# Third graph stage of a GNN kernel sums rows already multiplied with a 64 column weight

### Which function is being tuned?

```python
def gcn_conv(x, edge_index, W, b):           # W: 128 x 64
    dinv = rsqrt(deg)                         # with self-loops
    norm = dinv[src] * dinv[dst]
    h = x @ W
    agg = segment_sum(h[src] * norm[:, None], dst, num_segments=n)
    return agg + b
h = relu(gcn_conv(x, edge_index, W_conv, b_conv))
y = h @ W_lin + b_lin                         # W_lin: 64 x 128
x = layernorm(x + y)
...
```

### Which lines change?

Stage 1 (the second) now goes on after its normalisation: TensorE transposes the new rows (`normed`), ScalarE copies them, TensorE multiplies them with `wc` (`narrowed`), and VectorE scales the 64 columns by `dinv`. Their three bf16 parts are laid into two tiles: the first two side by side as one 128 column tile, the third with 64 columns of zeros. Stage 2 makes two products a block from them, and `turned` multiplies with `twice`, two 64x64 identities stacked, which adds the halves. Turns of stage 1 stand 8 beats apart, not 4. The third scatter list is divided 152, 80, 152, 152 over stages 1 to 4. One semaphore replaces seven in a path that these inputs do not take.

```diff
--- before.py
+++ after.py
@@ -50,6 +50,8 @@
 LOWS = [min(max((15 * c - 56) >> 1, 0), 2 * P - WIN) for c in range(CHP)]
 LEAD, TRAIL = 6, 8
 GAP = 4
+FAR = 8
+QUOTA = [0, 152, 80, 152, 152]
 SLOTS = 6
 UNIT = 4
 ZQ = 2
@@ -64,7 +66,7 @@
 
 class Split:
 
-    def __init__(self, sparse, dense, lead=LEAD, trail=TRAIL):
+    def __init__(self, sparse, dense, lead=LEAD, trail=TRAIL, gap=GAP):
         self.sparse, self.dense, self.lead, self.trail = sparse, dense, lead, trail
         self.ns = sum(sparse)
         assert self.ns + sum(dense) == TILES and not any(w % 2 for w in sparse) and set(dense[:-1]) == {4}
@@ -81,7 +83,7 @@
         self.rank = {(o[1], o[4]): r for r, o in enumerate(self.order)}
         self.turns = [self.order[0][0] + 1]
         for o in self.order[1:]:
-            self.turns.append(max(o[0] + 1, self.turns[-1] + GAP))
+            self.turns.append(max(o[0] + 1, self.turns[-1] + gap))
         self.zeros = 7 * (len(dense) - 1) + -(-TILES // (28 if dense[-1] == 1 else 7))
         self.zeros_short = 4 * len(dense)
 
@@ -105,7 +107,8 @@
 FIRST = Split([4, 4], [4] * 10 + [1], 108, -6)
 EARLY = Split([4, 4], [4] * 10 + [1], 12, 8)
 LATE = Split([4, 4, 4, 4, 2], [4] * 7 + [3], 9, -2)
-SPLITS = [FIRST] + [EARLY] * 4 + [LATE] * 9
+SECOND = Split([4, 4], [4] * 10 + [1], 12, 8, FAR)
+SPLITS = [FIRST, SECOND] + [EARLY] * 3 + [LATE] * 9
 CUT = 6
 AHEAD_OF_ROWS = 60
 
@@ -290,6 +293,7 @@
 
         w0 = sb("w0", [P, 4, D])
         wc = sb("wc", [P, D1])
+        twice = sb("twice", [P, D1])
         wlin = sb("wlin", [D1, D])
         bc = sb("bc", [D1, 1])
         w2 = sb("w2", [P, 2, D])
@@ -369,7 +373,8 @@
         lanes_in, p_flag, v_flag, lanes_ready, x_copied, kept = names(
             "lanes_in p_flag v_flag lanes_ready x_copied kept")
         zeroed_counts, zeroed_weights = ([sem(f"zeroed_{m}{i}") for i in range(ZQ)] for m in ("counts", "weights"))
-        back = [sem(f"back{g}") for g in range(GROUPS)]
+        back = sem("back")
+        norm_rdy, norm_ps, norm_turned, narrow_ps = names("norm_rdy norm_ps norm_turned narrow_ps")
         acc_final = sem("acc_final")
         v_same, e_out, lanes_free, w_nat = names("v_same e_out lanes_free w_nat")
         scattered = [sem(f"scattered{q}") for q in range(QS)]
@@ -445,6 +450,16 @@
 
         def x_of(a):
             return hcur if a % 2 == 0 else acc
+
+        def parts_of(a):
+
+            if a == 2:
+                return [high_parts[0][:, :, 0, :], low_part[0]]
+            return [part_of(a, k) for k in range(PARTS)]
+
+        def narrow_part(k):
+
+            return low_part[0][:, :, 0:D1] if k == 2 else high_parts[0][:, :, 0, k * D1:(k + 1) * D1]
 
         def part_of(a, k):
 
...
@@ -644,7 +659,7 @@
                 for i in range(LISTS[1].lane):
                     scatter(1, i)
                 pool.wait_ge(lanes_ready, 3)
-                quota = -(-LISTS[2].lane // (STAGES - 1))
+                assert sum(QUOTA) == LISTS[2].lane
                 for a, p in enumerate(SPLITS):
                     rows_from = A["x"] if a == 0 else tables[a % 2]
                     if a:
@@ -662,12 +677,11 @@
                         pool.indirect_dma_start(out=ring_f[:, slot, :], out_offset=None, in_=rows_from[:, :],
                                                 in_offset=bass.IndirectOffsetOnAxis(ap=f_src[:, c:c + 1], axis=0)
                                                 ).then_inc(chunk_in[slot], 16)
-                        while 0 < a < STAGES and put * p.pairs * CHP < (c + 1) * (quota - WINDOW):
-                            scatter(2, (a - 1) * quota + put)
+                        while 0 < a < STAGES and put * p.pairs * CHP < (c + 1) * (QUOTA[a] - WINDOW):
+                            scatter(2, sum(QUOTA[:a]) + put)
                             put += 1
-                    while 0 < a < STAGES and put < quota:
-                        if (a - 1) * quota + put < LISTS[2].lane:
-                            scatter(2, (a - 1) * quota + put)
+                    while 0 < a < STAGES and put < QUOTA[a]:
+                        scatter(2, sum(QUOTA[:a]) + put)
                         put += 1
 
             def whole(way):
@@ -754,6 +768,8 @@
                 hT = hT4[G % 2][:, 0:w, :].rearrange("p t d -> p (t d)")
                 if G >= 2:
                     act.wait_ge(lin_done, G - 1)
+                if a <= 2 and G - GROUP0[1] >= 2:
+                    act.wait_ge(narrow_ps, min(G - GROUP0[1] - 1, SECOND.ng))
                 act.activation(zT, bank[:, 0:w * P], ACT.Copy).then_inc(z_done, 1)
                 if turns_back(kind):
                     act.wait_ge(f_zt_ps, turn_no(a, r) + 1)
@@ -793,6 +809,9 @@
                     return
                 if kind in ("hop1", "hop2"):
                     return
+                if kind == 1:
+                    act.wait_ge(norm_ps, r + 1)
+                    act.activation(zT, t_bank[0][:, 0:w * P], ACT.Copy).then_inc(norm_turned, 1)
                 act.wait_ge(xo_rdy, xo_turn(a, r) + 1)
                 if kind in (0, 1, 2, 3):
                     act.dma_start(tiles_v(a + 1)[:, cols, :], t4[G % 2][:, 0:w, :]).then_inc(rows_out, 16)
@@ -1020,7 +1039,26 @@
                             for n in range(HB):
                                 edges(a, p, batch, n)
 
+            def normed(r):
+                pe.wait_ge(norm_rdy, r + 1)
+                for j in range(SECOND.order[r][3]):
+                    ins = pe.transpose(t_bank[0][:, j * P:(j + 1) * P], xres[:, SECOND.order[r][2] + j, :], ident[:, :])
+                ins.then_inc(norm_ps, 1)
+
+            def narrowed(r):
+                pe.wait_ge(norm_turned, r + 1)
+                for j in range(SECOND.order[r][3]):
+                    ins = pe.matmul(t_bank[0][:, j * D1:(j + 1) * D1], zT4[(GROUP0[1] + r) % 2][:, j, :], wc[:, :],
+                                    start=True, stop=True)
+                ins.then_inc(narrow_ps, 1)
+
             def posts(beat):
+                for a, r in turning(beat - 5):
+                    if a == 1:
+                        narrowed(r)
+                for a, r in turning(beat - 4):
+                    if a == 1:
+                        normed(r)
                 for g in turning(beat - 2):
                     if KINDS[g[0]] == 2:
                         mixed(*g)
@@ -1056,10 +1094,11 @@
                     return
                 ends = m == 4 * TILES * k + w * (TILES - 1)
                 if a < STAGES:
-                    for i in range(PARTS):
-                        ins = pe.matmul(bank[:, 0:w * P], part_of(a, i)[:, first + o, :],
+                    parts = parts_of(a)
+                    for i, part in enumerate(parts):
+                        ins = pe.matmul(bank[:, 0:w * P], part[:, first + o, :],
                                         room_short[:, n % SLOTS, o * w * P:(o + 1) * w * P],
-                                        start=begins and i == 0, stop=ends and not own and i == PARTS - 1)
+                                        start=begins and i == 0, stop=ends and not own and i == len(parts) - 1)
                 else:
                     ins = pe.matmul(bank[:, 0:w * P], x_of(a)[:, first + o, :], room[:, n % SLOTS, o * w * P:(o + 1) * w * P],
                                     start=begins, stop=ends)
@@ -1070,9 +1109,10 @@
 
             def selves(a, bank, first, w, shared=False):
                 for i in range(w):
-                    for k in range(PARTS):
-                        ins = pe.matmul(bank[:, i * P:(i + 1) * P], part_of(a, k)[:, first + i, :], ident_short[:, :], start=False,
-                                        stop=i == w - 1 and k == PARTS - 1, skip_group_check=shared)
+                    parts = parts_of(a)
+                    for k, part in enumerate(parts):
+                        ins = pe.matmul(bank[:, i * P:(i + 1) * P], part[:, first + i, :], ident_short[:, :], start=False,
+                                        stop=i == w - 1 and k == len(parts) - 1, skip_group_check=shared)
                 return ins
 
             def edges(a, p, batch, n):
@@ -1104,7 +1144,7 @@
                 for j in range(w):
                     z = zT4[G % 2][:, j, :]
                     if KINDS[a] == 2:
-                        ins = pe.matmul(t_bank[0][:, j * D1:(j + 1) * D1], z, wc[:, :], start=True, stop=True)
+                        ins = pe.matmul(t_bank[0][:, j * D1:(j + 1) * D1], z, twice[:, :], start=True, stop=True)
                     elif KINDS[a] not in (0, 1):
                         ins = pe.transpose(t_bank[0][:, j * P:(j + 1) * P], z, ident[:, :])
                 if uses_h(KINDS[a]):
@@ -1413,6 +1453,7 @@
             place(1)
             dve.wait_ge(p_tabs, 1)
             link(V.tensor_copy(w0[:, :, :].rearrange("p w d -> p (w d)"), pstep[0][:, :]))
+            V.tensor_tensor(twice[:, :], ident[:, 0:D1], ident[:, D1:D], ALU.add)
             common = count[0]
 
             def tables():
```

(22 more changed lines are left out.)

### What does the profiler show before the change?

How to read it: one execution, slowest core, us unless ns; L and a number is a source line. 1 busy time by engine, 2 the same in 40 slices (tenths; PEclk the granted TensorE clock), 3 DMA queues, 4 the chain that set the end, 5 groups by cost and what they waited for, 6 DMA issues and landing times.

```text
span 6760.4 us, 79703 instructions
## 1 busy us (share of the span) xinstructions
PE 6191.5 (92%) x27591; PEld 3702.6 (55%) x27592; DVE 2162.0 (32%) x8268; ACT 309.1 (5%) x843; POOL 4723.8 (70%) x4963
## 2 busy tenths in 40 slices
PE   0299965999999999899999999999999999999998
PEld 0299633555555555455555555555555555655555
DVE  8644641333222212222222233222223322222244
ACT  0000000000000000000000000000000000000000
POOL 1777777667667677677677676776767767677676
PEclk9755687999999999999999999999999999999999
DMA  9476344666766777688888888888888888888887
GB/s 351 150 311 275 93 132 126 200 207 194 208 193 202 212 206 225 202 293 289 285 289 288 294 296 278 287 283 289 289 298 291 286 284 289 281 290 291 304 292 228
DMA packets 582308, 1703.65 MB, mean 252 GB/s; under 512 B 163618, under 2 KB 325595, under 8 KB 479520
## 3 DMA queue, kind: packets, MB, share of 16 engines
q1 hardware_dynamic: 316850, 1337.89, 58.1%
q0 software_dynamic: 157712, 240.14, 12.3%
q10 hardware_dynamic: 107388, 120.98, 5.2%
HBM read 1476.44 MB, written 223.40 MB: 251 GB/s over the span
## 4 chain that ended last, share of the span: by engine, by line
PE 69%; POOL 12%; DMA 11%; issue 8%; DVE 1%; SPq 0%; POOLq 0%; ACT 0%; ACTq 0%; DVEq 0%
PE pwide L1064 35%; PE pwide L1060 20%; PE pstep L1093 9%; POOL counts L619 6%; DMA ring_f<-table,f_src 5%; POOL ring_f L662 5%; DMA counts<-lane_val,lane_idx 4%; DMA counts<-zz 2%; PE pwide L1151 1%; PE pwide L1150 0%; POOL weights L619 0%; PE pwide L1109 0%; POOL ring_f L635 0%; PE pwide L1146 0%; PE pwide L1074 0%
## 5 line engine op out<-in xcount | busy, mean ns | idle before, releaser
L662 POOL DMA_INDIRECT ring_f<-table,f_src x3492 | 3321.5, 951 | 1444.1 <-issue 909.9
L1064 PE MATMUL pwide<-room,acc 128*128 128x512 f32 (+1 forms) x3920 | 1765.1, 590 | 20.1 <-DMA room<-weights 20.1
L1064 PE MATMUL pwide<-room,hcur 128*128 128x512 f32 (+1 forms) x3136 | 1406.1, 588 | 0.0
L1093 PEld LDWEIGHTS pstep<-hot,ring_f 128*128 128x128 f32 x7272 | 999.8, 192 | 496.8 <-issue 355.7
L1628 DVE TENSOR_SCALAR hot<-iota,f_win,f_wgt 128x64 f32<-128x64 f32 x2916 | 730.4, 334 | 1539.5 <-PE pstep L1093 1533.7
L1064 PEld LDWEIGHTS pwide<-room,acc 128*128 128x128 f32 x3920 | 706.4, 192 | 656.8 <-issue 607.3
L1093 PE MATMUL pstep<-hot,ring_f 128*128 128x64 f32 x7272 | 972.0, 267 | 74.5 <-DMA ring_f<-table,f_src 73.4
L1060 PE MATMUL pwide<-room,hcur 128*128 128x512 bf16 (+1 forms) x3234 | 906.2, 367 | 80.0 <-DMA room<-counts 80.0
L1060 PE MATMUL pwide<-room 128*128 128x512 bf16 (+1 forms) x2695 | 974.1, 366 | 0.0
L619 POOL DMA_INDIRECT counts<-lane_val,lane_idx x724 | 712.7, 984 | 354.6 <-issue 202.2
L1064 PEld LDWEIGHTS pwide<-room,hcur 128*128 128x128 f32 x3136 | 563.0, 191 | 505.2 <-issue 465.5
(11 more groups left out here) (309 smaller groups left out, 2406.7 us busy)
## 6 DMA issues: line engine op xcount, KB each, us to landing
room<-weights SPq DMA_DIRECT2D x700, 1024.0 KB
room<-counts SPq DMA_DIRECT2D x600, 512.0 KB
room<-weights SPq DMA_DIRECT2D x156, 768.0 KB
weights<-zz SPq DMA_DIRECT2D x56, 1792.0 KB
counts<-zz ACTq DMA_DIRECT2D x44, 1568.0 KB, 8.5
ring_f<-table,f_src POOLq DMA_INDIRECT x3492
room<-weights SPq DMA_DIRECT2D x56, 512.0 KB
table<-acc ACTq DMA_DIRECT2D x56, 256.0 KB
```

The costliest lines, as they stand in the source:

```text
L662: pool.indirect_dma_start(out=ring_f[:, slot, :], out_offset=None, in_=rows_from[:, :], in_offset=bass.IndirectOffsetOnAxis(ap=f_src[:, c: ...
L1064: ins = pe.matmul(bank[:, 0:w * P], x_of(a)[:, first + o, :], room[:, n % SLOTS, o * w * P:(o + 1) * w * P], start=begins, stop=ends)
L1093: ins = pe.matmul(bank[:, low:low + WIN], row, one, start=begins, stop=ends and not own, skip_group_check=True)
```

### How fast was the old version?

| | before |
|---|---|
| timed runs, median | 6760.11 us |
| profiled execution, its own time | 6762.21 us |
| its span | 6760.4 us |
| mean granted TensorE clock | 0.945 |
| TensorE matmul busy | 92% |
| GpSimd busy | 70% |
| VectorE / ScalarE busy | 32% / 5% |
| float32 products of the sweep (L1064), of the chain that ended last | 55% |
| bf16 products of the sweep (L1060), of that chain | 20% |
| GpSimd issuing scatters (L619) and gathers (L662), of that chain | 11% |

### What happened to the run time?

The edit saved 1.1% of the run time.

The changed kernel takes 6685.47 us (median of 4 runs, 6675.43 to 6690.34) beside 6756.53 us for the kernel before in the same comparison (6749.62 to 6764.83): 71 us less, ratio 0.9891 with a 95% interval of 0.9878 to 0.9904. The prediction was 6702 us, 6672 to 6738.

A forecast was written before the change was run, and what follows sets the result against it. The prediction took TensorE to bound the kernel in stages 1 to 4. Its terms, -111 + 25 + 8 + 6 + 15 = -57 us, gave 6702 us, 8 times in 10 within 6672 to 6738.

The forecast's parts named there:

- The removed products: Third stage, TensorE: one product of three goes, 106 us for 490 full blocks and about 5 us for the rest.
- 6 us of new waits: ScalarE, once a group: shorter beats should cost about 6 us more in waits.
- The added transpositions and 64 column products: Second stage, TensorE: 49 float32 transposes and 49 products with the weight add about 25 us.
- Rows that come later to the third stage: Start of third stage: rows leave the second some ten beats later, so the first gathered batch is awaited some 8 us.
- GpSimd behind the fifth stage: Fifth stage's end: 18 more scatters are 23 us against about 20 us of slack; 15 us taken as lost.
- The way to the other side: GpSimd cannot follow the shortened stage, trailing scatters delay later gathers, the gain is gone: 6780 us; slower given 0.02.

### Why was the prediction right?

The change made the kernel 71 us faster (6756.5 to 6685.5 us) where 57 were forecast (6702 us). The main cause is the one forecast: TensorE has two products a block for three in the third stage, and that stage fell from 403 to 303 us. With the third product put back alone the kernel took 6781.6 us, 96 us more.

- **The removed products: forecast 111 us, less 6 us of new waits that the shorter beats (a beat is 11 steps of the product loop) bring; measured 105 us net.** Putting the product back made the third stage 105 us longer. The 490 full blocks at 0.216 us (33 products start in 7.12 us) are the sum's best term; these runs do not tell its 111 us and the 6 us of waits apart.
- **The added transpositions and 64 column products: forecast 25 us, measured 14.** This is the term of the sum that was mis-sized. The second stage grew from 398 to 412 us, and making all the added ones twice cost another 14.5 us. The sum took a duration of some 0.27 us for each of the two. Durations overlap: in the timeline a product costs 0.21 us a tile and a transposition 0.11, together 16 us for 49 tiles.
- **Rows that come later to the third stage: forecast 8 us, measured some 5.** With the third product put back, and so at the old length of the beats, the third stage took 408 us for 403. Waits for gathered rows rose from 5.5 to 17.8 us over all stages. Putting the second stage's turns, the points at which a finished group of tiles gets its small products, 6 beats apart for 8 changed nothing (6687.1 us); 4, as before, was not run.
- **GpSimd behind the fifth stage: forecast 15 us, measured 4.** The reasoning failed here, not only the size. I held the 20 us wait before the sixth stage to be a matter of how many scatters the fifth stage has. It is set by the last gather, which follows TensorE's pace, and by the 40 scatters that come behind it in any case, 51 us. With 14 fewer scatters in the fifth stage of the changed kernel the wait was 20.8 us, where it was 22. The 18 added ones mostly fitted into 24 us in which GpSimd had waited for TensorE; in the changed kernel 1.5 us of that are left.
- **The fourth stage: not in the sum, measured 7.** It went from 376 to 383 us, and back to 377 with the third product put back. GpSimd still works off scatters of the short third stage when it begins, so its first gather starts 20 us into the stage, and 15 with the third product back.
- **The way to the other side** was the right danger, and the uneven division of the scatters wards it off. With the list divided evenly the kernel took 6724.6 us, 39 us more: GpSimd issues one gather or scatter every 1.27 us, 278 of them do not fit into 303 us, the third stage took 351 us, and TensorE waited 38.8 us for gathered rows in it. The uneven list alone, with three products, gave no gain (ratio 1.0008, 0.9998 to 1.0017). So more than half of the gain depends on a part that is worth nothing by itself.

The terms as they came out: -105 + 14 + 5 + 7 (fourth stage) + 4 (fifth stage and the wait behind it) = -75 us from the second stage to the sixth, and -72 in the spans. The forecast of -57 laid 11 us too much on GpSimd's end, 11 on the small products and 3 on the later rows, and left out the 7 us of the fourth stage. That the total still came this near is the large first term's doing, and in part luck, since the term that was left out makes up for some of what the others were too large.

### What carries over to other kernels?

When a stage is made shorter, count what every other engine has to do within it, by instructions times their distance, and compare that with the new length: here GpSimd's 278 instructions at 1.27 us needed 353 us in a stage of 303, and moving work of its to the long neighbours was worth 39 of 71 us. The same count tells how far it can go: with one product a block, another 106 us of TensorE's time taken out, the total fell by only 13 us. Price short TensorE operations by the distance of their starts, not by their duration, and ask of a wait at a stage's end whether more room would end it or whether a fixed tail behind a paced instruction does.

### What did the runs show of the hardware?

A transposition of a 128x128 float32 tile lasts 274 ns in the rows, but four in a row hold the following products up by 0.43 us only, 0.11 us each. The Trainium skill, page "TensorE: Matmul & The Clock Gate", section "Part 4: PE-mode transpose", gives some 275 ns for a 128x128 bf16 transposition within a kernel. This trace has the same as the duration of a float32 one, and shows that in a row the cost on TensorE is less than half of it.

Short waits can cost TensorE twice. After waits of 1.19 and 2.14 us for gathered rows its granted clock was 0.50 for 5 us and the products stood 0.43 us apart for 0.215, another 2.3 us. With one product a block and 45.8 us of such waits in the third stage its mean granted clock there was 0.86, where it is 0.98 in the changed kernel.

An indirect DMA of 128 elements of 4 bytes cost GpSimd 0.98 us and 0.30 us to the next, much as a gather of 128 rows of 512 bytes did (0.96 us), so for these two the number of instructions and not the bytes sets GpSimd's time.
